# An attention block on one core: one 64-row stretch a period, attention by quarters, dense products on column halves

### What is the reference?

```python
# x: (16, 512, 32, 32); s = 1024 positions
xg = xf.reshape(b, 32, 16, s)
xn = (xg - mean(xg)) * rsqrt(var(xg) + 1e-5) * norm_g + norm_b
q, k, v = split(einsum('oc,bcs->bos', qkv_w, xn) + qkv_b)      # 8 heads of 64
w = softmax(einsum('bhct,bhcs->bhts', q * scale, k * scale))   # over s
a = einsum('bhts,bhcs->bhct', w, v)
out = xf + einsum('oc,bcs->bos', proj_w, a) + proj_b
```

### What was edited?

A period on TensorE becomes turn, scores, scores, turn, and then attention and dense work. The fourth bank joins the turns: each tile has two banks, which it uses in alternate periods. The attention is made by quarters (256 queries, all eight key blocks at once) into a bank of the tile's pair in even periods, in place of 512 queries spread over four periods. A dense chunk of an even period has two pieces of half the width, the first in the odd period ahead of it. Each dense product is issued as two 128x64 products on column halves. VectorE and ScalarE follow this order: subtractions of the first tile, both maxima, subtractions of the second tile, other work. The buffer of the drained chunks has three places in place of two, and some steps of the normalisation move.

```diff
-        turned = psum("turned", [P, 3, HALF])
-        att_acc = psum("att_acc", [P, HALF])
+        turned = psum("turned", [P, 4, HALF])
...
+    def pieces(b, chunk):
+        return 1 if b < 0 or chunk[0] % 2 or (b, chunk[0]) == (0, 0) else 2
+    def work_at(b, j):
+        chunk = chunk_at(b, j)
+        work = [(b, chunk, pieces(b, chunk) - 1)] if chunk else []
+        if j % 2:
+            b, j = (b, j + 1) if j + 1 < PERIODS else (b + 1, 0)
+            if b < B and chunk_at(b, j):
+                work.append((b, chunk_at(b, j), 0))
+        return work
...
-        def turned_bank(J, bank):
-            return turned[:, (2 * J + bank) % 3, :]
+        def turned_bank(J, tile, bank):
+            return turned[:, (J + tile) % 2 * 2 + bank, :]
+        def dense_bank(J, k):
+            return turned_bank(J, 0, k if J % 2 else 1)
+        def att_bank(quarter):
+            return turned[:, {1: 1, 2: 0, 3: 3}.get(2 * HB * B - quarter, 0), 0:QUARTER]
...
             def split_product(dst, w, r, n, count):
                 for j, (i, k) in enumerate(((0, 0), (1, 0), (0, 1))):
-                    last = nc.tensor.matmul(dst, w(i), r(k), start=n == 0 and j == 0, stop=n == count - 1 and j == 2)
+                    for h in range(2):
+                        at = slice(h * HD, (h + 1) * HD)
+                        last = nc.tensor.matmul(dst[at, :], w(i)[:, at], r(k), start=n == 0 and j == 0,
+                                                stop=n == count - 1 and j == 2)
...
-            def attend(half, s, last_block):
+            def attend(quarter):
+                half, q0 = quarter // 2, quarter % 2 * QUARTER
...
+                for s in range(ST):
+                    for j, (i, k) in enumerate(((0, 0), (1, 0), (0, 1))):
+                        for head in range(2):
+                            last = nc.tensor.matmul(att_bank(quarter)[head * HD:(head + 1) * HD, :],
+                                                    v_sb[:, pair % 3, s, i, head * HD:(head + 1) * HD],
+                                                    pT[:, half % 2, k, s, head, q0:q0 + QUARTER],
+                                                    start=s == 0 and j == 0, stop=s == ST - 1 and j == 2)
...
             def period(b, j, J, first, final):          # TensorE
                 pe.wait_ge(probs_ready, 2 * J + 1)
+                    pe.wait_ge(pT_lo, 4 * J)
+                turn_tile(J, 0)
...
                     score_tile(c)
+                pe.wait_ge(probs_ready, 2 * J + 2)
+                if scored:
+                    score_tile(c + 1)
...
+                    for work in work_at(*((b, j - 1) if j else (b - 1, PERIODS - 1))):
+                        pe.wait_ge(*drained(*work))
+                if J >= 7 and J % 2:
+                    pe.wait_ge(att_scaled, (J - 7) // 2 + 1)
+                turn_tile(J, 1)
+                pe.wait_ge(pT_lo, 4 * J + 1)
+                if J >= 6 and J % 2 == 0:
+                    attend(J // 2 - 3)
+                for k, (at_batch, chunk, piece) in enumerate(work_at(b, j)):
+                    if k or J % 2 == 0:
+                        pe.wait_ge(pT_lo, 4 * J + 2)
+                    dense_chunk(at_batch, chunk, dense_bank(J, k), piece)
...
             def period(b, j, J, first, final):          # ScalarE
+                turned_hi(J, 0)
...
+                turned_hi(J, 1)
                 if scored:
+                    exp_tile(b, 2 * j + 2)
                     exp_tile(b, 2 * j + 3)
+                for k, (at_batch, chunk, piece) in enumerate(work_at(b, j)):
+                    drain_dense(at_batch, chunk, dense_bank(J, k), piece)
...
             def period(b, j, J, first, final):          # VectorE
+                if j % 2 and J >= 7:
+                    scale_att((J - 7) // 2)
...
+                turned_lo(J, 0)
                 if scored:
                     max_tile(b, t + 2)
+                    max_tile(b, t + 3)
...
+                turned_lo(J, 1)
                 if j % 4 == 1 and J >= 8:
                     att_split_hi(J // 4 - 2)
```

More of the change, by code:

```diff
@@ L93, in attention_block @@
     BEFORE = [(0, "g", 0, 0), (0, "g", 0, 1), (0, "q", 4, 0), (0, "k", 4, 0), (0, "k", 4, 1), (0, "q", 4, 1),
-              (0, "v", 4, 0)]
-    FIRST_VALUES = [(n, "v", 0, n - 2) for n in (3, 4, 5)]
+              (0, "v", 4, 0), (0, "v", 4, 1)]
+    FIRST_VALUES = [(n, "v", 0, n - 1) for n in (3, 4)]
     FIRST_DENSE = len(BEFORE)
@@ L141, in casts_to, with signal, count_of @@
         return CASTS[PLACE[(pair, kind, part)] + 1]
+    def pieces(b, chunk):
[8 more added lines that the diff above has]
+        return work
+    DONE, DRAINED = {}, {}
+    def signal(b, kind, pair, part, piece):
+        DONE[(b, kind, pair, part, piece)] = len(DONE) + 1
+        if kind not in ("g", "f"):
+            semaphore = kind if kind in ("p", "t") else "qkv"
+            DRAINED[(b, kind, pair, part, piece)] = 1 + sum(1 for d in DRAINED if semaphore == (
+                d[1] if d[1] in ("p", "t") else "qkv"))
+    for chunk in BEFORE:
+        signal(-1, *chunk[1:], 0)
+    for b in range(B):
+        for j in range(PERIODS):
+            for at, chunk, piece in work_at(b, j):
+                signal(at, *chunk[1:], piece)
+            if b == 0 and 2 * j == FOLD_STEP:
+                signal(b, "f", 0, 0, 0)
+            if b < B - 1 and 2 * j in (MEAN_STEP, VARIANCE_STEP):
+                signal(b, "g", 0, int(2 * j == VARIANCE_STEP), 0)
+    LOOP_DONE = len(DONE)
+    for part in range(PARTIAL, N_PROJ):
+        signal(B - 1, "t", 0, part, 0)
+    def count_of(counts, b, kind, pair, part):
+        return max(counts[key] for key in counts if key[:4] == (b, kind, pair, part))
     def dense_count(b, kind, pair, part):
-        count = FIRST_DENSE + sum(len(signals_of(n == 0, n == B - 1)) for n in range(b))
-        return count + [d[1:] for d in signals_of(b == 0, b == B - 1)].index((kind, pair, part)) + 1
+        return count_of(DONE, b, kind, pair, part)
     with ExitStack() as ctx:
@@ L288, in x_of, with drained @@
             return x_in[:, n % X_BUFS, :]
-        def turned_bank(J, bank):
-            return turned[:, (2 * J + bank) % 3, :]
-        def dense_bank(J):
-            return turned[:, (2 * J + 2) % 3, :]
+        def turned_bank(J, tile, bank):
[4 more added lines that the diff above has]
+            return turned[:, {1: 1, 2: 0, 3: 3}.get(2 * HB * B - quarter, 0), 0:QUARTER]
         def first_bank(i):
-            return turned[:, (i - 2) % 3, :] if i >= 2 else att_acc[:, :]
+            return turned[:, (i - 2) % 3, :] if i >= 2 else turned[:, 3, :]
         def last_proj_bank(part):
             return scores[:, part % 4 // 2, part % 2 * HALF:(part % 2 + 1) * HALF]
-        def drained(b, chunk):
+        def drained(b, chunk, piece):
             _, kind, pair, part = chunk
[L307 to L310, removed]
             if kind == "g":
                 return gn_done, 20 * b + (33, 37)[part]
-            return qkv_full, place(b, chunk) + 1
+            semaphore = {"p": proj_biased, "t": part_biased}.get(kind, qkv_full)
+            return semaphore, DRAINED[(b, kind, pair, part, piece)]
         def last_drained(part):
@@ L344, in split_product, with dense_chunk @@
                 for j, (i, k) in enumerate(((0, 0), (1, 0), (0, 1))):
-                    last = nc.tensor.matmul(dst, w(i), r(k), start=n == 0 and j == 0, stop=n == count - 1 and j == 2)
+                    for h in range(2):
+                        at = slice(h * HD, (h + 1) * HD)
+                        last = nc.tensor.matmul(dst[at, :], w(i)[:, at], r(k), start=n == 0 and j == 0,
+                                                stop=n == count - 1 and j == 2)
                 return last
-            def dense_chunk(b, chunk, bank):
+            def dense_chunk(b, chunk, bank, piece=0):
                 _, kind, pair, part = chunk
                 h = pair % CT
+                n_pieces = 1 if kind in ("g", "f", "l") else pieces(b, chunk)
+                width = HALF // n_pieces
+                first_position = piece * width
+                if kind in ("q", "k", "p", "t"):
+                    bank = bank[:, 0:width]
                 if kind == "g":
@@ L355, in dense_chunk @@
                     src = mean_var[:, :, 0] if part == 0 else c_var[:, :]
-                    last = nc.tensor.matmul(bank[:, 0:CT], group_mean[:, :], src, start=True, stop=True)
+                    for h in range(2):
+                        at = slice(h * HD, (h + 1) * HD)
+                        last = nc.tensor.matmul(bank[at, 0:CT], group_mean[:, at], src, start=True, stop=True)
                 elif kind == "f":
@@ L412, in dense_chunk @@
                         pe.wait_ge(w_ready, 4 if kind == "q" else 5)
+                    n0 = part * HALF + first_position
                     o = (0 if kind == "q" else C) + h * P
@@ L417, in dense_chunk @@
```

(163 more changed lines are left out.)

122 lines of the change are left out of this document (42 added, 80 removed).

### Where does the old version spend its time?

One profiled execution on the slowest core, in us unless ns is written; L12 is line 12 of the kernel. 1 busy time (PEld: TensorE's weight loads), 2 busy tenths in 40 slices (PEclk: granted clock), 3 DMA queues, 4 the chain that ended last, 5 costly groups with the idle time before them and its releaser, 6 DMA issues.

```text
span 3440.5 us, 87686 instructions
## 1 busy us (share of the span) xinstructions
PE 3402.3 (99%) x36464; PEld 1915.8 (56%) x36464; DVE 2952.9 (86%) x4565; ACT 2655.2 (77%) x4747; POOL 947.9 (28%) x920
## 2 busy tenths in 40 slices
PE   6999999999999999999999999999999999999999
PEld 3555555555555555555555555555555555555554
DVE  8888888888888888888888888888888888888887
ACT  5787877778777787777877778787787877878776
POOL 2222322323232232322323223232232322323222
PEclk9999999999999999999999999999999999999999
DMA  3112221222212222222221212222122221222112
GB/s 120 37 55 81 67 80 42 71 78 69 81 54 71 64 71 84 61 60 63 78 83 58 69 50 87 74 61 75 48 81 75 60 84 40 80 80 67 47 32 93
DMA packets 218636, 234.82 MB, mean 68 GB/s; under 512 B 27776, under 2 KB 153728, under 8 KB 218240
## 3 DMA queue, kind: packets, MB, share of 16 engines
q1 hardware_dynamic: 218240, 229.22, 22.6%
HBM read 136.33 MB, written 34.08 MB: 50 GB/s over the span
## 4 chain that ended last, share of the span: by engine, by line
PE 97%; DVE 2%; ACT 0%; DMA 0%; issue 0%; POOL 0%; SPq 0%; DVEq 0%; ACTq 0%
PE turned L345 40%; PE scores L431 22%; PE att_acc L440 21%; PE turned L452 14%; DVE neg_max L746 1%; DVE pT L754 1%; PE scores L345 0%; DMA pT<-x 0%; DVE w_qkv L834 0%; PE scores L356 0%; DVE xn L901 0%; DVE k_nat L797 0%; DVE stats L710 0%; DVE w_proj L864 0%; ACT xn L598 0%
## 5 line engine op out<-in xcount | busy, mean ns | idle before, releaser
L746 DVE TENSOR_REDUCE neg_max<-scores 128x1 f32<-128x1024 f32 x1024 | 1251.9, 1223 | 454.5 <-PE scores L431 447.2
L619 ACT ACTIVATE pT<-turned 128x512 f16<-128x512 f32 x2048 | 1111.3, 594 | 483.9 <-PE turned L452 480.4
L754 DVE TENSOR_TENSOR pT<-turned,pT 128x512 f16<-128x512 f32 x2048 | 1309.3, 681 | 3.0 <-ACT pT L619 3.0
L608 ACT ACTIVATE probs<-scores,neg_max 128x1024 f32<-128x1024 f32 x1024 | 1143.9, 1117 | 8.1 <-DVE neg_max L746 6.5
L431 PE MATMUL scores<-k_nat,q_nat 64*128 64x512 f16 x3072 | 837.9, 380 | 4.2 <-ACT probs L608 3.6
L431 PE MATMUL scores<-k_swap,q_swap 64*128 64x512 f16 x3072 | 837.9, 380 | 0.0
L452 PEld LDWEIGHTS turned<-ident,probs 64*128 64x128 f32 x16384 | 671.7, 139 | 215.7 <-DVE pT L754 13.3
L440 PE MATMUL att_acc<-pT,v_sb 128*64 128x512 f16 x6144 | 761.4, 383 | 0.1
L345 PE MATMUL turned<-xn,w_qkv 128*128 128x512 f16 x3072 | 711.3, 381 | 5.1 <-DVE w_qkv L834 5.0
L452 PE MATMUL turned<-ident,probs 64*128 64x64 f32 x16384 | 674.6, 222 | 11.7 <-DVE pT L754 11.6
L345 PEld LDWEIGHTS turned<-xn,w_qkv 128*128 128x128 f16 x3072 | 280.9, 98 | 328.5 <-DVE w_qkv L834 5.1
(11 more groups left out here) (74 smaller groups left out, 1591.2 us busy)
## 6 DMA issues: line engine op xcount, KB each, us to landing
x_in<-x SPq DMA_DIRECT2D x240, 256.0 KB, 3.3
q_swap<-q_nat SPq DMA_DIRECT2D x256, 128.0 KB, 2.4
recip_rows<-recip_dram SPq DMA_DIRECT2D x256, 128.0 KB, 3.1
resid<-x SPq DMA_DIRECT2D x128, 256.0 KB, 3.4
out<-out_sb SPq DMA_DIRECT2D x120, 256.0 KB, 2.4
k_swap<-k_nat SPq DMA_DIRECT2D x128, 128.0 KB, 2.4
recip_dram<-recip_turned SPq DMA_DIRECT2D x512, 1.0 KB
att<-att_spare SPq DMA_DIRECT2D x32, 256.0 KB, 3.1
```

The lines of the kernel that those rows point to most:

```text
L608: nc.scalar.activation(probs[:, t % 2, :], scores[:, t % 2, :], ACT.Exp, bias=neg_max[:, t % 4:t % 4 + 1], accum_out=row_sum[:, t // 8 % 2 ...
L619: nc.scalar.activation(pT[:, half % 2, 0, :, tile, q0:q0 + HD], turned_bank(J, bank).rearrange("p (s q) -> p s q", q=HD), ACT.Copy)\
L746: nc.vector.tensor_reduce(neg_max[:, t % 4:t % 4 + 1], scores[:, t % 2, :], AX.X, ALU.max, negate=True).then_inc(max_ready, 1)
L754: nc.vector.tensor_tensor(part[1], turned_bank(J, bank).rearrange("p (s q) -> p s q", q=HD), part[0], ALU.subtract).then_inc(pT_lo, 1)
```

### What were the times without the change?

| | |
|---|---|
| median of 3 runs | 3442.24 us (3440.97 to 3442.72) |
| profiled execution | 3442.27 us, its span 3440.5 us |
| TensorE busy | 3402.3 us (99%), granted clock 1.0 |
| VectorE busy | 2952.9 us (86%) |
| ScalarE busy | 2655.2 us (77%) |
| GpSimd busy | 947.9 us (28%) |
| chain that ended last | PE 97%, DVE 2% |

### What was expected?

TensorE was taken to bound the steady part: 3,442 us less 123 for round trips gives 3,319, plus 25 for narrower products 3,344, plus some 6 for VectorE 3,350 us; range 3,285 to 3,430 in 8 cases of 10.

### Did it help?

The kernel now needs 1.5% less time.

The change takes the kernel from 3,442.05 us (four runs, 3,440.97 to 3,442.72) to 3,389.22 us (four runs, 3,388.08 to 3,389.62): 53 us less, a ratio of 0.9846 with a 95% interval of 0.9833 to 0.986. The time lies inside the range; the gain is 53 us where 92 were forecast.

What follows compares the result with a forecast made beforehand.

Steps and rivals of the forecast that it cites:

- What binds the kernel: Steady part: TensorE bounds it without waits, 6.65 us a period, 512 periods making 3,405 of the 3,442 us.
- The main cause: TensorE: one round trip fewer per period between 64-row and 128-row products saves 0.24 us, 123 us over 512 periods.
- the step that failed: Removed round trip on TensorE saves in all 512 periods; only 25 us for narrower products and 6 for VectorE given back.
- Narrower pieces: Dense work and attention of even periods in 256-wide products, with twice the weight loads: 0.05 us a period, 25 us in all.
- VectorE as the next limit: VectorE comes close to TensorE's 6.40 us a period; some 6 us added where its other work misses the loop's gap.
- The loop foreseen: A turn waits for the previous turn's subtractions: four subtractions, two maxima, a copy and a turn, 6.26 us before handovers.
- the 6.76 us that the prediction feared: VectorE loop with 0.3 us handovers and 0.2 us casts and statistics missing the gap: 6.76 us a period, kernel 3,500 us.

### Why was the prediction right in direction and too large in size?

**What binds the kernel: right in the middle of the run.** There TensorE works without a wait, before and, but for two periods of an image, after. A period takes 6.61 to 6.64 us before and 6.45 to 6.49 after. A small product of 64 rows added to the kernel after, once a period, adds 0.017 us a period, so what TensorE does is what counts there. The 6.65 us that the prediction added up for a period before is a little long, as it counted every dense chunk at 2.73 us: a middle image takes 6.62 us a period.

**The main cause: right, and a little smaller.** The gain comes from the one round trip less per period between 64-row and 128-row products on TensorE. Breaking the 64-row stretch of the kernel after with one small 128-row product a period gives 3,505.1 us; the same product with 64 rows, which leaves the stretch whole, gives 3,398.0 us. The 107 us between them are 0.21 us a period. The prediction read 0.24 us from the edges of the groups in the chain, 123 us in all.

**Where the rest of it went: the step that failed.** The prediction took the removed round trip as net in all 512 periods, less some 30 us for narrower products and for VectorE. The runs and the traces show four parts in its place.

- The stretch that is left opens with a turn, no longer with a score tile. In the kernel before, a score tile opened it with 0.76 us, where one inside a stretch takes 0.65: 0.11 for the opening. After, the turn takes 0.65 against 0.49, so 0.16. That is 0.05 us a period, some 25 us, and was left out of the sum. A small 64-row product put ahead of this turn did not save it: product and turn took 0.66 us, and the kernel 3,397.3 us.
- The first and the last image gained nothing. Fourteen images in the middle gained 4.17 us each, 58.4 us; the first got 5.0 us longer, the last with what follows 2.4 us longer; 1.9 us came off the start. Two images of gain, 8.3 us, are missing, and 5.5 us net were lost beside, 14 us in all. Some of their periods have no dense chunk or a smaller one, and there VectorE sets the time (below). In the last image, one more output chunk is also left for behind the periods: 27 products in place of 18, 5.83 us in place of 3.99.
- Two periods of each image in the middle are longer than the others after, 6.72 and 6.70 us in place of 6.48 and 6.46, where VectorE has most other work. That is 0.48 us an image, by estimate 7 us in the fourteen.
- The narrower products of the attention cost something, by estimate 0.015 us a period or 8 us (below).

From the 107 us, then, 25, 14, 7 and 8 go off, and 53 are left. The last two are small differences of pieces in the chain and were not tested each by itself.

**Narrower pieces: 0.05 us a period forecast, and most of it not there.** The last attention of the run is worth four periods of it. Between full-width dense products 96 products of 256 columns took 5.36 us (with full width put back in the kernel after) and 48 of 512 took 5.30 (in the kernel before), 0.015 us a period more; in the kernel after, where its neighbours have its shape, it took 5.24. The column halves, counted as a cost for their weight loads, are in the end a gain: with full-width products put back the kernel took 3,411.8 us, 22.6 us more, because attention and dense work then differ in shape, and each change costs 0.11 us (1.42 us in place of 1.31 for the piece behind the attention). They bring no better pace: in the kernel before, where no such change of shape can be saved, the halves alone gave 3,453.9 us, 12 us more than without. A weight load takes 110 ns on halves and 98 ns in full, as the groups of the two pages show, and twice as many are issued; yet an all-dense stretch took 4.02 to 4.05 us on halves and 4.04 in full, so they hide behind the products. That most of these 25 us stayed away while the 25 us of the opening were left out is luck: the two nearly cancel.

**VectorE as the next limit: right as a loop, but 6 us was too little.** The loop foreseen, in which a turn waits for the subtractions of the turn before, is in the trace. It was put at 6.26 us (its terms add up to 6.25) and takes 6.30 where nothing else holds the period. The timeline of the last image shows one round of it (start us, us, engine, operation):

```profile
3315.24 0.71 PE L501 MATMUL turned<-ident,probs 64*128 64x64 f32 x16 [1.05 <-ACT probs L653]
...
3316.01 1.09 ACT L665 ACTIVATE pT<-turned 128x512 f16<-128x512 f32 x2 [0.30 <-PE turned L501]
3316.64 1.29 DVE L796 TENSOR_TENSOR pT<-turned,pT 128x512 f16<-128x512 f32 x2 [1.55 <-ACT pT L665]
...
3317.85 2.35 DVE L787 TENSOR_REDUCE neg_max<-scores 128x1 f32<-128x1024 f32 x2
3319.10 1.11 ACT L653 ACTIVATE probs<-scores,neg_max 128x1024 f32<-128x1024 f32 x1 [0.27 <-DVE neg_max L787]
...
3320.11 1.28 DVE L796 TENSOR_TENSOR pT<-turned,pT 128x512 f16<-128x512 f32 x2
...
3321.54 0.71 PE L501 MATMUL turned<-ident,probs 64*128 64x64 f32 x16 [1.06 <-ACT probs L653]
```

The profile puts the wait of the last row down to ScalarE's exponentials, the second of which ended last. But the kernel makes this turn wait for the first of them only (`probs_ready`, 2J + 1), which was done over 1 us earlier, and for all four subtractions (`pT_lo`, 4J). These ended at 3,321.39 us, so the loop closes through them, as foreseen. Its handovers did not make it the 6.76 us that the prediction feared: VectorE's four subtractions and two maxima follow each other closely and take 4.75 us, against 5.17 by their mean lengths.

In the middle the loop lies 0.2 us below TensorE's period. It binds where TensorE has less to do, above all in four periods of the first image and three of the last, which have no dense chunk, and in the last five, whose output chunks have 9 products in place of 12. From turn to turn the four of the first image take 27.1 us in place of 21.5, and seven of the last eight periods 44.4 us in place of 39.5. In the order of the kernel before, VectorE worked there without a gap (7.00 of 7 us, from 183 to 190), 5.1 to 5.6 us a period without a dense chunk; in the new order it waits for a turn and a copy in each period. These 10 us, and the 7 of the two long periods, stand against the 6 of the prediction.

In the first image TensorE's clock falls as well, behind such waits. The windows (us, PE busy (x), PEld busy (x), DVE, ACT and POOL busy (x), clock, DMA share, GB/s) and the chain of the kernel after show it:

```profile
175.00:183.00 8.00, 5.11 (x88) 3.89 (x84) 7.96 (x13) 5.92 (x12) 3.07 (x3) 1.00 0.32 82
183.00:190.00 7.00, 4.72 (x48) 3.21 (x50) 5.83 (x9) 3.96 (x8) 2.54 (x2) 0.57 0.24 77
```

```profile
185.28 1.12 PE turned L501 x16
186.40 2.56 PE scores L478 x12
```

TensorE is busy for 5.11 of 8 us while VectorE is busy for 7.96; then the granted clock is 0.57 of 2.4 GHz, so mostly 1.2 GHz, and two score tiles take 2.56 us in place of 1.29. The kernel before had 7.15 of 8 us busy at that place and kept its full clock. In the last image the same happens for a shorter time: TensorE is idle for 3.74 us ahead of the turn at 3,327.78 us, and from 3,327.6 to 3,331.2 us the granted clock is 0.53.

### What carries over to other kernels?

When TensorE is the limit at 99% busy, count the changes of product shape per period as well as the columns: here one round trip between 64-row and 128-row products was 0.21 us, and a change between 128x128 and 128x64 products 0.11 us, whatever the pace inside the runs. A twin experiment prices such an edge cleanly: the same small product in the shape that breaks the stretch and in the one that doesn't. Of such a saving, count only the periods that TensorE bounds, and reckon anew with what now opens the stretch. A new order of the work can lengthen a loop through another engine, as here from 5.1 to 5.6 us to 6.3; look for the periods with less work than the others, for there it shows first. Where the profile puts a wait down to one engine, check it against what the instruction waits for in the kernel.

### What did the runs show of the hardware that was not expected?

A tiny operation of VectorE can take as long as the one that GpSimd runs beside it. The square of the deviations (128x4 elements) took 0.16 us before, with no GpSimd operation beside it in the place looked at (2,018.97 us); after, a subtraction of GpSimd starts at the same time, as the timeline (start us, us, engine, operation) shows:

```profile
1991.14 1.16 POOL L1002 TENSOR_TENSOR k_nat<-qkv,k_nat 128x512 f16<-128x512 f32 x1 [5.33 <-DVE k_nat L842]
1991.17 1.16 DVE L767 TENSOR_TENSOR dev<-dev 128x4 f32<-128x4 f32 x1
```

The group's mean is 1,088 ns in 16 executions after, against 162 before. The Trainium skill ("SBUF — State Buffer", SBUF: two separate sides) states that a VectorE operation with two inputs in SBUF and a GpSimd operation that reads SBUF exclude each other for a whole instruction; the square has both inputs in SBUF, and the rows agree, 1.16 us for each. The chain of waits runs through this square and on to score products that begin late, in a period of 6.72 us in place of 6.48; that the one makes the other was not tested.

Weight loads on column halves are slower one by one, 110 against 98 ns, and there are twice as many of them. The Trainium skill ("TensorEngine Tiling (Array Packing)", Tile-to-Partition Mapping, Restrictions) says that column tiling disables the fast weight load; the two means agree with that, but here the loads stay behind the products, and nothing of it reaches the time.
